# Attention's rows divided on GpSimd inside attention instead of on VectorE in routing

**Profile.** How to read it: one execution, slowest core, us unless ns; L and a number is a source line. 1 busy time by engine, 2 the same in 40 slices (tenths; PEclk the granted TensorE clock), 3 DMA queues, 4 the chain that set the end, 5 groups by cost and what they waited for, 6 DMA issues and landing times.

```text
span 1453.5 us, 47879 instructions
## 1 busy us (share of the span) xinstructions
PE 1346.4 (93%) x18797; PEld 912.7 (63%) x18797; DVE 1116.8 (77%) x3166; ACT 959.3 (66%) x1929; POOL 459.2 (32%) x852
## 2 busy tenths in 40 slices
PE   5999979999999999999999999997899779999996
PEld 3666633555555555555555555553688669999996
DVE  5888759899899989999999998995387645555553
ACT  4777634788788788888888887886322245555553
POOL 3222411323222322323232323232267722222222
PEclk9999987999999999999999999999998779999998
DMA  5999983486667766565756575744677332222220
GB/s 174 288 272 279 233 267 61 69 150 142 140 127 161 127 128 107 99 107 97 107 98 108 95 111 83 113 85 114 216 248 253 130 107 72 65 72 72 73 64 25
DMA packets 161215, 194.04 MB, mean 133 GB/s; under 512 B 60509, under 2 KB 125022, under 8 KB 157792
## 3 DMA queue, kind: packets, MB, share of 16 engines
q1 hardware_dynamic: 141312, 163.00, 51.6%
q0 software_dynamic: 6480, 16.92, 3.2%
q10 hardware_dynamic: 13200, 11.06, 2.5%
HBM read 112.77 MB, written 78.27 MB: 131 GB/s over the span
## 4 chain that ended last, share of the span: by engine, by line
PE 78%; DVE 6%; DMA 6%; SPq 3%; issue 2%; ACT 2%; POOL 2%; ACTq 0%; DVEq 0%; POOLq 0%
PE psum L1046 17%; PE psum L1024 16%; PE psum L990 16%; PE psum L1628 9%; PE psum L1641 8%; PE psum L642 7%; DVE masked_row L957 4%; PE psum L653 3%; DMA qst<-rsum_dram 2%; ACT pT L895 1%; DMA kparts<-parts 1%; PE psum L1616 1%; POOL dealt L1232 1%; SPq L117 1%; SPq L115 1%
## 5 line engine op out<-in xcount | busy, mean ns | idle before, releaser
L957 DVE CUSTOM_DVE_ANT_0 masked_row<-psum,causal 128x128 bf16<-128x128 f32 (+7 forms) x1024 | 713.9, 754 | 67.5 <-PE psum L990 64.7
L895 ACT ACTIVATE pT<-psum 128x512 f32<-128x512 f32 (+2 forms) x1248 | 617.5, 575 | 140.0 <-PE psum L1024 135.0
L1024 PE MATMUL psum<-qst,kst 99*32 99x512 bf16 (+14 forms) x6144 | 420.9, 316 | 28.7 <-ACT pT L895 15.5
L990 PE MATMUL psum<-kst,qst 96*32 96x512 bf16 (+14 forms) x6144 | 402.0, 319 | 11.0 <-DVE mneg L957 8.8
L1046 PE MATMUL psum<-pT,vst 128*32 128x512 f32 (+3 forms) x3072 | 340.2, 490 | 3.6 <-issue 2.4
L990 PEld LDWEIGHTS psum<-kst,qst 96*32 96x32 bf16 x6144 | 187.0, 97 | 158.7 <-DVE mneg L957 72.8
L1024 PEld LDWEIGHTS psum<-qst,kst 99*32 99x32 bf16 x6144 | 184.0, 95 | 160.0 <-ACT pT L895 79.9
L835 POOL TENSOR_SCALAR_AFFINE_SELECT pT<-pT 128x512 f32<-128x512 f32 x256 | 161.7, 638 | 384.7 <-ACT pT L895 384.5
L1628 PE MATMUL psum<-hT_m,vst 128*128 128x128 f32 x1136 | 140.6, 278 | 0.0
L1513 POOL DMA_INDIRECT out<-aT,token_m x71 | 69.9, 984 | 207.0 <-DVE aT L1558 202.9
L1628 PEld LDWEIGHTS psum<-hT_m,vst 128*128 128x128 f32 x1136 | 134.8, 195 | 0.1
(11 more groups left out here) (138 smaller groups left out, 1230.8 us busy)
## 6 DMA issues: line engine op xcount, KB each, us to landing
qst<-qparts SPq DMA_DIRECT2D x192, 128.0 KB, 6.2
kst<-kparts SPq DMA_DIRECT2D x192, 128.0 KB, 6.5
attn_dram<-oT SPq DMA_DIRECT2D x64, 256.0 KB, 4.6
qparts<-parts SPq DMA_DIRECT2D x64, 192.0 KB, 4.7
kparts<-parts SPq DMA_DIRECT2D x32, 384.0 KB, 5.5
rows_m<-dealt SPq DMA_DIRECT2D x71, 130.0 KB, 2.1
xt<-L_attn_x_in SPq DMA_DIRECT2D x16, 512.0 KB, 5.7
xz_dram<-xz SPq DMA_DIRECT2D x16, 512.0 KB, 4.1
```

The source lines that it names most:

```text
L895: act.activation(pT[:, n % 3, h0:h0 + nh, 0:cols], psum[:, 4 + number % SB, 0:nh * cols].rearrange("p (h n) -> p h n", h=nh), ACT.Exp, sca ...
L957: dve.tensor_tensor_reduce(masked_row[:, buf, a * cols:(a + 1) * cols], flat[:, at0:at0 + cols], causal[:, S - cols:S], -1.0, 3e38, ALU.ad ...
L990: mm = pe.matmul(dst[c0:c0 + STRIP, at0 + t0:at0 + end], q[:, c0:c0 + STRIP], kst[0:KROWS, slot, h, t0:end], start=True, stop=(t1 < cols o ...
L1024: mm = pe.matmul(psum[c0:c0 + STRIP, 4 + number % SB, a * cols + skip:(a + 1) * cols], kst[0:MROWS, slot, h0 + a, j * P + c0:j * P + c0 + ...
```

**Timings so far.**

| what | value |
|---|---|
| time, median of 3 | 1450.0 us (1446.01 to 1453.23) |
| profiled execution, its own time | 1455.3 us |
| its span | 1453.5 us |
| busy over the span | PE 93%, DVE 77%, ACT 66%, POOL 32% |
| 940 to 980 us (attention) | PE 38.63, DVE 36.75, ACT 33.22, POOL 11.59 us; clock 1.00; DMA share 0.52 |
| 1080 to 1100 us (routing) | PE 20.00, DVE 18.14, ACT 5.70, POOL 16.72 us; clock 1.00; DMA share 0.79 |
| 180 to 210 us (end of projections) | PE 22.97 us of 30, DMA share 1.05, 306 GB/s |
| GpSimd's mask of 128x512 (L835) | 638 ns, x256 |

**Task.**

```python
y = layernorm(layernorm(x), w, b)
q, k, v = (einsum('bsd,hde->bhse', y, w) for w in (wq, wk, wv))
weights = softmax(einsum('bhse,bhte->bhst', q, k) / 4 + causal)
attn = einsum('bhst,bhte->bshe', weights, v).reshape(b, s, 256)
x = x + attn @ wo + layernorm(x)
h = layernorm(x)
gates = softmax((h @ w_red) @ wg_n.T); idx, score = argmax(gates), max(gates)
x = x + h + score * (gelu(h @ W1[idx] + b1[idx]) @ W2[idx] + b2[idx])
```

**Change tried.** Attention's rows stay in a ring of five buffers. Their sums are stored and loaded back spread over 128 partitions, inverted by VectorE per group, stored, and loaded broadcast over the rows; GpSimd multiplies two groups later, and the normalised rows are stored by chunk. Routing's feed is one transfer per chunk, used by TensorE as it lands; up to 12 chunks can be in flight, and eight are loaded in the last two groups. Besides, at the boundary of projections and attention the first two groups' stacks are loaded in six blocks over iterations 1 to 3 instead of all in iteration 5, and ScalarE evacuates the first chunk before it scales the second.

```diff
 def load_attention(eng, feed, n):
-    at, rs = feed_views(feed, n)
-    tokens = slice(n % 2 * CH, (n % 2 + 1) * CH)
-    for k in range(DK):
-        heads = feed["attn"][n // 2 + k * B].rearrange("(h w) n -> h w n", w=VW)
-        eng.dma_start(at[:, k], heads[:, 0:HD, tokens]).then_inc(feed["at_in"][n % FEEDS], 16)
-        inverse = feed["inverse"][n // 2 + k * B, :, tokens].rearrange("h (x n) -> h x n", x=1)
-        eng.dma_start(rs[:, k], inverse.broadcast_to([H // 2, HD, CH])).then_inc(feed["at_in"][n % FEEDS], 16)
+    heads = feed["attn"][n].rearrange("(h w) k n -> h w (k n)", w=VW)
+    eng.dma_start(feed_view(feed, n), heads[:, 0:HD]).then_inc(feed["at_in"][n % FEEDS], 16)
...
+def store_sums(eng, tail, group, half):
+    wait(eng, tail["oT_ready"], 2 * group + half + 1)
+    eng.dma_start(tail["sum_rows"][group, half], tail["oT"][HD:P:VW, (2 * group + half) % RING]
+                  ).then_inc(tail["sums_out"], 16)
+
+def load_sums(eng, tail, group):
+    wait(eng, tail["sums_out"], 32 * (group + 1))
+    wait(eng, tail["rsum_ready"], group - 1)
+    eng.dma_start(tail["sums"][:, group % 2], tail["sum_rows"][group].rearrange("a h (b n) -> (a h b) n", n=SUMS)
+                  ).then_inc(tail["sums_in"], 16)
...
+def load_inverted(eng, tail, group):
+    wait(eng, tail["rsum_out"], 16 * (group + 1))
+    wait(eng, tail["normal"], 2 * group)
     for half in range(2):
+        inverse = tail["inverse"][group, half].rearrange("h (x n) -> h x n", x=1)
+        eng.dma_start(tail["spread"][:, half], inverse.broadcast_to([GH, VW, CH])
+                      ).then_inc(tail["spread_in"], 16)
+
+def normalised(eng, tail, group):
+    wait(eng, tail["spread_in"], 32 * (group + 1))
+    for half in range(2):
+        own = tail["oT"][:, (2 * group + half) % RING]
+        eng.tensor_tensor(own, own, tail["spread"][:, half], ALU.mult).then_inc(tail["normal"], 1)
+
+def store_attention(eng, tail, group):
+    pair, rows = group // 2, slice(group % 2 * GH * VW, (group % 2 + 1) * GH * VW)
+    for half in range(2):
+        wait(eng, tail["normal"], 2 * group + half + 1)
+        eng.dma_start(tail["attn"][2 * (pair % B) + half, rows, pair // B], tail["oT"][:, (2 * group + half) % RING]
+                      ).then_inc(tail["oT_out"][(2 * group + half) % RING], 16)
...
@@ projections, sync @@
-                    if i == N2 - 3:
...
-                        load_stack(sp, stacks, u)
+                    if 1 <= i <= 3:
...
+                        for group in range(2):
+                            load_stack(sp, stacks, group, (2 * (i - 1) + u,))
@@ attention, sync, for group in range(GROUPS) @@
                     load_max(group, 1)
                 if group:
-                    store(group - 1, 1)
+                    store_sums(sp, tail, group - 1, 1)
+                    load_sums(sp, tail, group - 1)
                 if group + 1 < GROUPS:
                     wait(sp, pv_done, STRIPS * NU * group)
                     load_v(group + 1)
                 if group + 2 < GROUPS:
                     load_stack(sp, stacks, group + 2)
-                if group % 2 == 0 and group:
-                    load_sums(sp, tail, group // 2 - 1)
-                if group % 2 and group > 1:
-                    store_inverted(sp, tail, group // 2 - 1)
-                store(group, 0)
+                else:
+                    sp.wait_ge(pv_done, STRIPS * NU * group)
+                    for u in range(RING):
+                        sp.wait_ge(tail["oT_out"][u], 16 * len(range(u, 4 * (B + 4), RING)))
+                    for n in range(4):
+                        load_attention(sp, feed, 4 * (group + 2 - GROUPS) + n)
+                        if group + 2 == GROUPS:
+                            load_residual(sp, feed, n)
+                store_sums(sp, tail, group, 0)
+                if group > 1:
+                    store_attention(sp, tail, group - 2)
                 if group + 1 < GROUPS:
                     for half in range(2):
                         if OWNER["m%d" % half]:
                             load_max(group + 1, half)
-                if group >= GROUPS - 2:
-                    sp.wait_ge(pv_done, STRIPS * NU * group)
-                    sp.wait_ge(tail["rsum_out"], 16 * ((group - 1) // 2))
-                    for n in range(EAGER):
-                        if n // 2 == group - (GROUPS - 2):
-                            load_attention(sp, feed, n)
-                            load_residual(sp, feed, n)
-            store(GROUPS - 1, 1)
+                if group:
+                    store_inverted(sp, tail, group - 1)
+                    load_inverted(sp, tail, group - 1)
+            store_sums(sp, tail, GROUPS - 1, 1)
@@ attention, gpsimd @@
+                        if entry[0] == NORMAL and group > 1:
+                            normalised(pool, tail, group - 2)
                         if entry[0] == PLACE and group + 1 < GROUPS:
                             place(group + 1)
@@ routing, sync @@
-            for n in range(EAGER, NCH):
-                wait(sp, aT_ready, n + 1 - FEEDS)
...
+            load_sums(sp, tail, GROUPS - 1)
+            store_attention(sp, tail, GROUPS - 2)
+            for n in range(RESIDUALS, NCH):
                 wait(sp, x1_ready, n + 1 - RESIDUALS)
                 load_residual(sp, feed, n)
+                ahead = n + 4
...
+                if ahead < NCH:
+                    wait(sp, wo_ready, ahead + 1 - FEEDS)
+                    load_attention(sp, feed, ahead)
+                if n == RESIDUALS + INVERT_LAST:
+                    store_inverted(sp, tail, GROUPS - 1)
+                    load_inverted(sp, tail, GROUPS - 1)
+                if n == RESIDUALS + NORMAL_LAST:
+                    store_attention(sp, tail, GROUPS - 1)
@@ routing, gpsimd @@
+                if n == NORMAL_LAST:
+                    normalised(pool, tail, GROUPS - 1)
@@ routing, vector @@
                 choose(n - 2)
-                if n + 1 >= AHEAD and not absent(n + 1):
-                    weighted(dve, feed, route, n + 1)
```

More of the change, by code:

```diff
@@ L72, in wait_alone, with load_stack @@
         eng.sem_inc(passed, 1)
-def load_stack(eng, stacks, group):
+def load_stack(eng, stacks, group, blocks=range(6)):
     qparts, kparts, qst, kst, stack_in = stacks
@@ L83, in load_stack @@
         for k in range(times):
+            if row // HD not in blocks:
+                row += HD
+                continue
             eng.dma_start(qst[row:row + HD, slot].rearrange("e a h n -> e a (h n)"),
@@ L95, in load_values, with feed_view @@
     eng.dma_start(early["vraw"][:, group % 2], src.rearrange("(t p) n -> p t n", p=P)).then_inc(early["v_in"][group % 2], 16)
[L98 to L106, removed]
-def load_attention(eng, feed, n):
-    at, rs = feed_views(feed, n)
-    tokens = slice(n % 2 * CH, (n % 2 + 1) * CH)
-    for k in range(DK):
-        heads = feed["attn"][n // 2 + k * B].rearrange("(h w) n -> h w n", w=VW)
-        eng.dma_start(at[:, k], heads[:, 0:HD, tokens]).then_inc(feed["at_in"][n % FEEDS], 16)
-        inverse = feed["inverse"][n // 2 + k * B, :, tokens].rearrange("h (x n) -> h x n", x=1)
-        eng.dma_start(rs[:, k], inverse.broadcast_to([H // 2, HD, CH])).then_inc(feed["at_in"][n % FEEDS], 16)
+def feed_view(feed, n):
+    slot, part = (GROUPS + n // 4) % STACKS, n % 4
+    stack = (feed["kst"][:, slot].rearrange("p h n -> p (h n)") if part < 2 else
+             feed["qst"][:, slot].rearrange("p a h n -> p (a h n)"))
+    return stack.bitcast(F32)[:, part % 2 * DK * CH:(part % 2 + 1) * DK * CH].rearrange("p (k n) -> p k n", k=DK)
+def load_attention(eng, feed, n):
+    heads = feed["attn"][n].rearrange("(h w) k n -> h w (k n)", w=VW)
+    eng.dma_start(feed_view(feed, n), heads[:, 0:HD]).then_inc(feed["at_in"][n % FEEDS], 16)
 def load_residual(eng, feed, n):
@@ L123, in load_residual @@
                   ).then_inc(feed["xz_in"][n % RESIDUALS], 16)
-def load_sums(eng, tail, pair):
-    for half in range(2):
[L129 to L139, removed]
@@ new lines, in inverted, with store_inverted @@
+def inverted(eng, tail, group):
+    wait(eng, tail["sums_in"], 16 * (group + 1))
+    wait(eng, tail["rsum_out"], 16 * (group - 1))
+    eng.reciprocal(tail["rsum"][:, group % 2], tail["sums"][:, group % 2]).then_inc(tail["rsum_ready"], 1)
+def store_inverted(eng, tail, group):
+    wait(eng, tail["rsum_ready"], group + 1)
+    eng.dma_start(tail["inverse"][group].rearrange("a h (b n) -> (a h b) n", n=SUMS), tail["rsum"][:, group % 2]
+                  ).then_inc(tail["rsum_out"], 16)
+def load_inverted(eng, tail, group):
+    wait(eng, tail["rsum_out"], 16 * (group + 1))
+    wait(eng, tail["normal"], 2 * group)
+    for half in range(2):
+        inverse = tail["inverse"][group, half].rearrange("h (x n) -> h x n", x=1)
+        eng.dma_start(tail["spread"][:, half], inverse.broadcast_to([GH, VW, CH])
+                      ).then_inc(tail["spread_in"], 16)
@@ L177, in build @@
```

(80 more changed lines are left out.)

26 lines of the change are left out of this document (11 added, 15 removed).

**Outcome.** Change in run time: +4.0%.

The changed kernel takes 1506.59 us (median; 1500.67 to 1517.87) against 1451.59 us for the kernel before: ratio 1.0395, 95% interval 1.0327 to 1.0463. It is slower by 55 us between the medians and by 57 by the ratio; the forecast was 1436.

The account below looks back on a forecast made before the run. The prediction took TensorE to bound attention (38.6 us busy of 40), then GpSimd's indirect stores (6.66 us a chunk); 1450 - 10 - 1 - 6 + 2 + 3 - 2 = 1436 us, 8 in 10 between 1421 and 1453.

Parts of the forecast that it names:

- The queue's added waits: Attention: SyncE's queue waits for stored sums before loading values, some 3 us later; allowed 0.1 us in each of 32 groups, 3 us.
- DMA has room in attention: Attention: assumption not written in the prediction, that the DMA engines can take the added transfers; no term in the sum.
- GpSimd's multiplications cost nothing in attention: Attention: two multiplications a group, about 1 us each, cost nothing since GpSimd is a third busy.
- The last maxima: End of attention: last two groups' feeds stand ahead of, not between, the maxima's two loads; 6 of TensorE's 7.4 us wait goes.
- Routing: After attention: vanishing transfer waits and earlier sums regain 10 us, the start 1 us; GpSimd's last-group multiplications add 2 us.
- The boundary: Between projections and attention: earlier stack loads leave the crowded end of the projections, 2 us gained.
- The strongest way to the other side: Attention: later values and more queue waits delay splitting the maxima; TensorE stalls 1 us a group, 32 us, 1465 us; slower 0.13.

**Why the prediction was wrong.**

The forecast was 1436 us, 8 in 10 between 1421 and 1453; measured were 1506.59, ratio 1.0395 (1.0327 to 1.0463). The main cause is the load of the broadcast inverses (GpSimd multiplies attention's rows by the inverses of their sums, and each inverse is loaded over all its rows), 512 KB a group in two transfers, each with four source rows. While it moves alone, the DMA share is 0.24 to 0.28 of 16 engines at about 100 GB/s, and the small transfers issued behind it land late: the 12 KB of row maxima 7.3 us after issue, where TensorE waits for them, and the 8 KB of row sums up to 6.7 us, where the queue waits and with it the values and stacks of the next groups. With each of these loads cut in four, bytes and place unchanged, the kernel took 1461.98 us, ratio 1.0099: 43 of the 57 us came back, and the sums held the queue for 1.75 us in most groups. That the form of this load is what costs is shown by that; that it is the four engines was read from the share and not isolated.

- **The queue's added waits, counted at 0.1 us a group, 3 us in all.** This is the step that failed. Attention, from the first to the last evacuation of its output, lengthened by 69.3 us (785.0 to 854.3), 2.2 us a group. I counted what the queue waits for, not what the new 512 KB load does to the transfers behind it: that load had no term in the sum. With the broadcast cut, attention is 28 us over before; with the values also loaded ahead of the wait for the sums, 20 us, and the time 1453.45 us, ratio 1.0030 instead of 1.0099. So the delay of the values that I had named costs about 10 us in all, not 3.
- **DMA has room in attention.** I did not write it, but the sum rests on it: the share was 0.52 to 0.70. A mean over 16 engines doesn't show four that are taken. The rest of the room went where the experts' weights are loaded: groups 3 to 11 took 29.8 us each instead of 24.9; with the weights loaded 16 groups later they took 26.1, and groups 19 to 27 rose from 25.4 to 28.6.
- **GpSimd's multiplications cost nothing in attention.** Not contradicted, though each took 1.28 us and not the estimated 1. With 16 of 512 columns multiplied one run took 1497.88 us, 9 us below the changed kernel; with the broadcast cut as well the time was 1469.12 us, no better than the 1461.98 with whole multiplications.
- **The last maxima: 6 us of TensorE's 7.4 us wait to be regained.** Wrong in sign: TensorE's wait for the last row maxima became 10.6 us. Four chunks' rows and four residuals, 4 MB, are now issued from 1037.14 us on, and the maxima's next load goes out at 1046.40, behind them, and lands 15.75 us later; the last broadcast had been issued at 1027.92. I had the feeds ahead of the maxima and took that for harmless. It is 11.7 us with the broadcast cut, too.
- **Routing, 11 us regained and 2 paid to GpSimd: 9 us.** Near. From the last evacuation of attention's output to the program's end it is 6.2 us less. The feeds' waits vanished and the pace of 6.66 us a chunk stood; but GpSimd waited 5.65 us for the last broadcast before its 2.48 us of multiplication, 8.1 us of pause where 2 were counted. The last sums no longer hold VectorE, as forecast. With the broadcast cut, the time from the last evacuation to the end is 410.0 us (1457.2 - 1047.2), 13.3 less than before; that is one profiled execution of each.
- **The boundary, 2 us gained.** Right in direction, mis-sized: the earlier stack loads and ScalarE's earlier evacuation alone, on the kernel before, gave 1439.24 us, ratio 0.993 (0.9893 to 0.9967), 10 us. TensorE was busy 38.69 us of the 40 from 160 to 200 us instead of 33.29, with a DMA share of 0.82 instead of 1.06.
- **The strongest way to the other side** was a stall of 1 us in every group, 1465 us. It named the right victim, TensorE waiting for the maxima, but by another way, late values; these account for about 10 us. It was too small by half and too unlikely: slower had 0.13.

Part of the loss is TensorE's clock: it fell to 0.50 after a wait for the maxima (367 to 370 us), and for the same multiplications TensorE was busy 1363.0 us instead of 1346.4. What that adds was not isolated from the waits.

Still open: with the broadcast cut and the values first, attention is 20 us longer than before (804.7 against 785.0) and the kernel 14 us behind the one with the boundary edits alone (1453.45 against 1439.24). The queue still waits 204 us in attention for the stored inverses, but whether that idle time costs anything was not isolated; moving the cut broadcast behind the maxima, which took that wait off the stretch ahead of them, cost 40 us instead of gaining (1461.98 to 1501.56).

**What to carry to other kernels.**

A transfer is not only its bytes and its place in the queue: look at how many DMA engines it keeps, by the share while it moves alone, before putting it ahead of small transfers that an engine waits for, and try it cut in pieces. In a queue issued in order, ask of a new transfer what stands behind it, and keep the stretch free from which the next group's loads leave; a move that frees one waiter can hold a worse one. A mean DMA share of 0.6 to 0.7 is no proof of room.

**What the runs showed that I had not expected.**

- A 512 KB load from four rows kept a DMA share of about a quarter for some 5 us, and 12 KB issued 2.8 us after it landed with it, 7.3 us after its own issue.
- Moving that load by one place in the program order, past a 12 KB load, made the kernel 60 us slower (1507 to 1567 us), and 40 us in the cut form (1462 to 1502).
- Eight issues instead of two take SyncE 4.4 us instead of 1.2, and the kernel with the eight was 45 us faster (1506.59 to 1461.98).
